# A decoder layer on eight cores: the output bias added to the token rows by GpSimd, and new orders of work

**Trace summary.** One profiled execution on the slowest core, in us unless ns is written; L12 is line 12 of the kernel. 1 busy time (PEld: TensorE's weight loads), 2 busy tenths in 40 slices (PEclk: granted clock), 3 DMA queues, 4 the chain that ended last, 5 costly groups with the idle time before them and its releaser, 6 DMA issues.

```text
span 253.2 us, 4303 instructions; the slowest of 8 cores (243.9 to 253.2 us)
## 1 busy us (share of the span) xinstructions
PE 223.5 (88%) x1779; PEld 160.1 (63%) x1781; DVE 173.8 (69%) x274; ACT 144.3 (57%) x150; POOL 23.8 (9%) x28
## 2 busy tenths in 40 slices
...
GB/s 86 229 344 333 330 153 285 223 153 334 250 179 48 326 294 1 105 68 38 132 1 3 0 3 0 4 53 36 0 127 0 44 1 0 0 3 0 85 83 83
DMA packets 35146, 28.08 MB, mean 111 GB/s; under 512 B 30252, under 2 KB 31148, under 8 KB 33208
## 3 DMA queue, kind: packets, MB, share of 16 engines
...
HBM read 19.36 MB, written 1.05 MB: 81 GB/s over the span
## 4 chain that ended last, share of the span: by engine, by line
PE 30%; DMA 22%; DVE 17%; ACT 13%; SPq 7%; issue 5%; POOL 5%; POOLq 0%; DVEq 0%; ACTq 0%
DMA c_in<-in_ctx 9%; PE psum L647 8%; PE psum L676 6%; DMA up_mem<-in_L_ffn_w_up 5%; PE psum L708 4%; DMA up_mem<-in_L_ffn_w_down 4%; DVE ffn_mem L1106 4%; DVE mneg L1024 3%; DMA ffn_mem<-ffn_mem 3%; POOL kst_in L1147 3%; ACT upT L749 3%; SPq L451 3%; PE psum L522 2%; ACT ffn_mem L716 2%; PE psum L668 2%
## 5 line engine op out<-in xcount | busy, mean ns | idle before, releaser
L1024 DVE TENSOR_REDUCE mneg<-psum 128x4 f32<-128x1024 f32 x32 | 37.7, 1214 | 2.5 <-PE psum L563 2.3
L716 ACT ACTIVATE ffn_mem<-psum 128x1024 f32<-128x1024 f32 (+2 forms) x24 | 20.7, 882 | 23.3 <-PE psum L668 10.1
L522 PE MATMUL psum<-x_mem,w_mem 128*128 128x256 f32 x96 | 25.6, 434 | 3.1 <-DMA w_mem<-in_L_attn_Wk 3.1
L522 PE MATMUL psum<-OT,w_mem 128*128 128x256 f32 x96 | 25.9, 434 | 0.0
L522 PEld LDWEIGHTS psum<-x_mem,w_mem 128*128 128x128 f32 x96 | 20.8, 220 | 7.1 <-issue 3.6
L522 PEld LDWEIGHTS psum<-OT,w_mem 128*128 128x128 f32 x96 | 21.1, 224 | 4.2 <-issue 0.6
L275 PE MATMUL psum<-ident 128*128 128x128 bf16 x219 | 18.1, 223 | 2.7 <-DVE mp L1030 1.4
L563 PE MATMUL psum<-kst,w_mem 96*128 96x256 bf16 x128 | 19.3, 282 | 0.8 <-DVE mp L1030 0.4
L275 PEld LDWEIGHTS psum<-ident 128*128 128x128 bf16 x219 | 14.6, 100 | 8.4 <-issue 3.4
L581 PE MATMUL psum<-w_mem,kst 98*128 98x512 bf16 x64 | 18.4, 383 | 1.6 <-DMA w_mem<-mp 0.7
L1106 DVE TENSOR_TENSOR ffn_mem<-ffn_mem 128x1024 f32<-128x1024 f32 x16 | 18.9, 1220 | 0.1
...
...
## 6 DMA issues: line engine op xcount, KB each, us to landing
...
```

What stands on the lines that cost most here:

```text
L522: mm(region(u, n)[:, e * L:(e + 1) * L], wT[w][:, c, e * P:(e + 1) * P], xT[n][:, c, :], start=c == 0 and e % (BANK // L) == 0, stop=False ...
L716: return nc.scalar.activation(dst, src, ACT.Copy)
L1024: nc.vector.tensor_reduce(mneg[:, i % 2, GQ * g:GQ * (g + 1)], region(u, i).rearrange("p (h t) -> p h t", h=GQ), AX_X, ALU.max, negate=Tru ...
```

**Starting point.**

| what | value |
|---|---|
| median of 3 runs | 256.89 us (254.66 to 257.47) |
| the profiled execution | 254.94 us, slowest span 253.2 us (core 0) |
| spans of the eight cores | 243.9 to 253.2 us |
| TensorE matmul | 223.5 us busy, 88% |
| VectorE | 173.8 us busy, 69% |
| ScalarE | 144.3 us busy, 57% |
| GpSimd | 23.8 us busy, 9% |
| HBM read, written | 19.36 MB, 1.05 MB |

**Computes.**

```python
def attn(x, Wq, bq, Wk, bk, Wv, bv, Wo, bo):          # linear attention, D = 512
    q, k, v = x @ Wq.T + bq, x @ Wk.T + bk, x @ Wv.T + bv
    phi_q, phi_k = elu(q) + 1.0, elu(k) + 1.0
    context = phi_q * cumsum(phi_k * v, axis=1) * 32 ** -0.5
    return context @ Wo.T + bo

def xattn(q, k, v): ...      # 32 query heads, 8 key heads of 16, softmax over 256 context rows, scores / 4
def h_bitlinear(x, w): ...   # Hadamard transform, 8-bit rounding by row, ternary weights by mean |w|
def ffn(x, w_gate, w_up, w_down):                     # 512 -> 2048 -> 512
    return h_bitlinear(silu(h_bitlinear(x, w_gate)) * h_bitlinear(x, w_up), w_down)

x = layernorm(x + attn(x, ...))                       # x (16, 256, 512)
x = layernorm(x + xattn(x, ctx_512, ctx_512))         # ctx_512 (16, 256, 128)
x = layernorm(x + ffn(x, ...))
```

**Change tried.** The bias bo no longer enters the output projection: its four matmuls (two row tiles of two sequences) are gone and the first product with Wo starts the sum. SyncE loads bo, broadcast to 128 partitions, into `att` behind the token rows of sequence 0, and a new GpSimd step `x_bo` adds it to the token rows of each sequence, which VectorE's addition now waits for. The bias rows in `brow` still hold bo. The lists of all engines are new; in SyncE's, among other things, the transposes of the context keys (x_kst) stand later, Wq (l_q), Wo (l_o) and three quarters of the up weights (l_ff.1) stand ahead of the first of them, and the two Hadamard matrices (l_had) stand behind the first load of the down weights. In the list of TensorE the numbers of spare matmuls differ too; of the lists of TensorE and ScalarE only the beginnings are shown, and that of VectorE is left out.

```diff
@@ -169,65 +169,64 @@
 
 
         orders = {
-            "sp": """l_xT.0@0 l_k.0@0 l_k.1@0 l_v@0 l_xT.1@0 l_had@0 l_k.3@0 l_k.2@0 l_xT.0@1 l_ff.0.0@0 l_q@0
-                l_ctx@0 l_ff.0.1@0 l_ff.0.2@0 l_ff.0.3@0 l_xT.1@1 x_kst@0 l_o@0 l_ctx@1 l_x@1 l_ff.1.0@0 l_x@0
-                x_kst@1 l_ff.1.1@0 l_ff.1.2@0 l_ff.1.3@0 x_stack.0.0@0 x_stack.0.1@0 x_stack.1.0@0 x_stack.1.1@0
-                t_load.2.0@0 t_load.2.1@0 t_load.2.2@0 t_load.2.3@0 s_mT@0 x_stack.0.0@1 x_stack.0.1@1 s_mT@1
+            "sp": """l_xT.0@0 l_k.0@0 l_k.1@0 l_v@0 l_k.3@0 l_xT.1@0 l_k.2@0 l_q@0 l_ff.0.0@0 l_ff.0.1@0 l_xT.0@1
+                l_ff.0.2@0 l_ctx@0 l_ff.0.3@0 l_o@0 l_ff.1.0@0 l_x@0 l_ff.1.3@0 l_ctx@1 l_xT.1@1 l_ff.1.2@0 x_kst@0
+                l_ff.1.1@0 l_x@1 x_stack.0.0@0 x_stack.0.1@0 x_stack.1.0@0 x_stack.1.1@0 t_load.2.0@0 l_had@0
+                t_load.2.1@0 t_load.2.2@0 t_load.2.3@0 s_mT@0 x_kst@1 x_stack.0.0@1 x_stack.0.1@1 s_mT@1
...
-            "pe": """x_k.0@0/3 x_k.1@0 x_v.0@0/1 x_v.1@0 x_v.2@0 x_k.2@0 x_v.3@0 x_k.3@0 x_q.0@0/0 x_q.1@0 x_q.2@0
-                x_q.3@0 x_k.0@1/2 x_k.1@1 x_k.2@1 t_sum.0@0/11 x_o.0@0/1 x_o.1@0 x_k.3@1 x_v.0@1/3 x_v.1@1 x_v.2@1
-                x_v.3@1 x_q.0@1/0 x_q.1@1 t_sum.1@0/6 s_max.0@0/2 x_q.2@1 x_q.3@1 s_max.1@0/3 s_max.2@0/2
-                s_max.3@0/1/43 s_max.4@0/0 x_o.0@1/3/1 s_max.5@0/1 s_max.6@0/2 s_max.7@0/0 x_o.1@1 s_mT@0/5/1
...
-            "act": """t_abs.0.0@0 x_k.3@0 t_abs.0.1@0 t_abs.0.2@0 x_q.3@0 t_abs.0.3@0 t_sign.0.0@0 t_sign.0.1@0
-                t_sign.0.2@0 t_sign.0.3@0 t_abs.1.0@0 x_k.3@1 x_s0.0@0 x_s0.1@0 x_s1.0@0 x_s1.1@0 t_abs.1.1@0
-                t_abs.1.2@0 t_abs.1.3@0 x_q.3@1 t_sign.1.0@0 t_sign.1.1@0 t_sign.1.2@0 t_sign.1.3@0 t_abs.2.0@0
-                t_abs.2.1@0 s_mT@0 t_abs.2.2@0 t_abs.2.3@0 x_s0.0@1 s_scores.0@0 s_scores.1@0 x_s0.1@1 x_s1.0@1
...
+            "pe": """x_k.0@0/0 x_k.1@0 x_v.0@0/2 x_v.1@0 x_v.2@0 x_k.2@0 x_k.3@0 x_q.0@0/3 x_q.1@0 x_q.2@0 x_v.3@0
+                x_q.3@0 x_v.0@1/0 x_v.1@1 t_sum.0@0/9 x_o.0@0/1 x_o.1@0 x_k.0@1/3 x_k.1@1 x_k.2@1 x_k.3@1 x_v.2@1
+                x_v.3@1 x_q.0@1/3 x_q.1@1 s_max.0@0/2 t_sum.1@0/5 x_q.2@1 x_q.3@1 s_max.1@0/2 s_max.2@0/0/18
+                s_max.3@0/2 s_max.4@0/1 x_o.0@1/3 s_max.5@0/1 s_max.6@0/2 s_max.7@0/0 x_o.1@1 s_mT@0/9 s_max.0@1/3
+                s_max.1@1/1/33 s_max.2@1/0/16 s_scores.0@0/3 s_scores.1@0/1 s_max.3@1/2 t_sum.2@0/4/3 s_pv.0@0/10
...
+            "act": """x_k.3@0 t_abs.0.0@0 t_abs.0.1@0 t_abs.0.2@0 x_q.3@0 t_abs.0.3@0 t_sign.0.0@0 t_sign.0.1@0
+                t_sign.0.2@0 t_sign.0.3@0 t_abs.1.0@0 x_s0.0@0 x_s0.1@0 x_s1.0@0 x_k.3@1 x_s1.1@0 t_abs.1.1@0
+                t_abs.1.2@0 t_abs.1.3@0 t_sign.1.0@0 x_q.3@1 t_sign.1.1@0 t_sign.1.2@0 t_sign.1.3@0 t_abs.2.0@0
+                t_abs.2.1@0 s_mT@0 t_abs.2.2@0 t_abs.2.3@0 x_s0.0@1 s_scores.0@0 s_scores.1@0 x_s0.1@1 s_pv.0@0
...
-            "pool": """x_prep@0 s_copy@0 x_prep@1 s_copy@1 x_o.1@0 x_pad.0@0 x_pad.1@0 x_pad.0@1 x_pad.1@1 x_o.1@1
-                d_ln@0 d_ln@1 c_dn@0 d_ln@2 c_dn@1 d_ln@3 c_dn@3 c_dn@2""",
...
+            "pool": """s_copy@0 x_prep@0 x_bo@0 x_o.1@0 x_pad.0@0 x_pad.1@0 s_copy@1 x_prep@1 x_bo@1 x_o.1@1
+                x_pad.0@1 x_pad.1@1 d_ln@0 d_ln@1 c_dn@0 d_ln@2 c_dn@1 d_ln@3 c_dn@3 c_dn@2""",
         }
 
         def parsed(entry):
@@ -298,6 +297,8 @@
         tern_made = sem("tern_made")
 
 
+        bo_loaded = sem("bo_loaded")
+        biased = signal("biased", 1)
         x_loaded = [sem(f"x_loaded{n}") for n in range(B)]
         xT_loaded = [[sem(f"xT_loaded{n}{k}") for k in range(2)] for n in range(B)]
         c_loaded = [sem(f"c_loaded{n}") for n in range(B)]
@@ -436,6 +437,8 @@
                 def l_x(self, n):
                     sp.wait_ge(bias_set, BIASES)
                     sp.dma_start(xin[n][:, :, :], x[n].rearrange("(t p) d -> p t d", p=P)).then_inc(x_loaded[n], 16)
+                    if n == 0:
+                        sp.dma_start(att[:, :], bo.rearrange("(o d) -> o d", o=1).broadcast_to([P, D])).then_inc(bo_loaded, 16)
 
                 def l_ff(self, n, m, k):
                     load_ff(m, k)
@@ -545,9 +548,8 @@
                         fill_begins(pe, "O", n)
                         after(pe, ctx_made, n)
                     o = region("O", n)[:, t * D:(t + 1) * D]
-                    mm(o, bsel[:, 3, 0:P], brow[:, :], start=True, stop=False)
                     for c in range(DC):
-                        last = mm(o, phiq[n][:, c, t * P:(t + 1) * P], wT["o"][:, c, :], start=False, stop=c == DC - 1)
+                        last = mm(o, phiq[n][:, c, t * P:(t + 1) * P], wT["o"][:, c, :], start=c == 0, stop=c == DC - 1)
                     if t == LT - 1:
                         fill_ends(last, "O", n)
 
@@ -993,7 +995,7 @@
 
                 def x_o(self, n, t):
                     unit_filled(dve, "O", n)
-                    dve.wait_ge(x_loaded[n], 16)
+                    after(dve, biased, n)
                     rows = xin[n][:, :, :].rearrange("p l d -> p (l d)")
                     nc.vector.tensor_tensor(rows, region("O", n), rows, ALU.add).then_inc(ln1.sem, 1)
                     after(dve, ln1, n, 1)
@@ -1153,7 +1155,7 @@
 
             class Pool:
                 def steps(self):
-                    return {"x_prep": self.x_prep, "x_pad": self.x_pad, "s_copy": self.s_copy, "x_o": self.x_o,
+                    return {"x_prep": self.x_prep, "x_bo": self.x_bo, "x_pad": self.x_pad, "s_copy": self.s_copy, "x_o": self.x_o,
                             "d_ln": self.d_ln, "c_dn": self.c_dn}
 
                 def x_prep(self, n):
@@ -1176,6 +1178,13 @@
                 def x_pad(self, n, t):
                     pool.wait_ge(tern_made, QUARTERS)
                     nc.gpsimd.memset(stk[LT * n + t][:, :, 6:8, :], 0.0).then_inc(pad_made, 1)
+
+                def x_bo(self, n):
+                    pool.wait_ge(x_loaded[n], 16)
+                    pool.wait_ge(bo_loaded, 16)
+                    nc.gpsimd.tensor_tensor(xin[n][:, :, :], xin[n][:, :, :],
+                                            att[:, :].rearrange("p (o d) -> p o d", o=1).broadcast_to([P, LT, D]), ALU.add)\
+                        .then_inc(biased.sem, 1)
 
                 def s_copy(self, n):
```

More of the change, by code:

```diff
@@ new lines, in decoder_layer @@
+            "pe": """x_k.0@0/0 x_k.1@0 x_v.0@0/2 x_v.1@0 x_v.2@0 x_k.2@0 x_k.3@0 x_q.0@0/3 x_q.1@0 x_q.2@0 x_v.3@0
[3 more added lines that the diff above has]
+                s_max.1@1/1/33 s_max.2@1/0/16 s_scores.0@0/3 s_scores.1@0/1 s_max.3@1/2 t_sum.2@0/4/3 s_pv.0@0/10
+                s_max.4@1/1/1 s_scores.2@0/3 s_scores.3@0/0 s_max.5@1/2/1 s_max.6@1/3 s_pv.1@0/7 s_scores.4@0/0/6
+                s_scores.5@0/2 s_scores.6@0/1 s_scores.7@0/3 s_max.7@1/0 s_pv.2@0/8/1 s_mT@1/9 s_max.0@2/0
+                s_max.1@2/1 s_pv.3@0/9 s_max.2@2/3/5 s_max.3@2/0 s_max.4@2/1 s_max.5@2/2/6 s_scores.0@1/3 s_out@0/0/2
+                s_scores.1@1/1 s_scores.2@1/3 s_scores.3@1/2 s_max.6@2/1 s_max.7@2/0 s_scores.4@1/3 s_pv.0@1/8
+                s_pv.1@1/7 s_mT@2/11 s_scores.5@1/2 s_max.0@3/1 s_scores.6@1/0 s_scores.7@1/3 s_max.1@3/2 s_pv.2@1/7
+                s_pv.3@1/6 s_max.2@3/0 d_hT@0/7 s_out@1/3 s_scores.0@2/1 s_scores.1@2/0 d_hx@0/8 s_scores.2@2/1
+                s_max.3@3/3 s_scores.3@2/0 s_pv.0@2/9 s_max.4@3/1/4 d_qx@0/8 s_max.5@3/0 s_max.6@3/3 c_gate.0@0/2
+                c_up.0@0/1 c_gate.1@0/0 d_hT@1/9 c_up.1@0/3 s_scores.4@2/1 d_hx@1/8 s_scores.5@2/0/4 s_scores.6@2/3
+                s_pv.1@2/9 s_scores.7@2/1 s_pv.2@2/8 d_qx@1/11 s_pv.3@2/5 c_gate.0@1/3 c_up.0@1/1 c_gate.1@1/2
+                c_up.1@1/3 c_dT.0@0/1 c_dT.0@1/0 c_dT.1@0/2 c_H.0@0/1 c_H.1@0/3 c_dT.1@1/2 c_Z.0@1/0 c_Z.1@1/2
+                s_out@2/1 s_max.7@3/3/1 c_zT.0@1/0 c_zT.1@1/1 s_mT@3/9 c_H.0@1/3 c_H.1@1/1 s_scores.0@3/0 c_dn@0/8
+                s_scores.1@3/0 s_scores.2@3/3/6 s_scores.3@3/2 s_scores.4@3/1 s_pv.0@3/4 s_pv.1@3/10 s_scores.5@3/2
+                s_scores.6@3/1 c_dn@1/10 d_hT@2/8 s_scores.7@3/0 d_hx@2/11 s_pv.2@3/4 s_pv.3@3/5 d_qx@2/7 s_out@3/3
+                c_gate.0@2/2/4 c_up.0@2/3/2 c_gate.1@2/0 d_hT@3/7/6 d_hx@3/6/8 c_up.1@2/2 d_qx@3/10/6 c_gate.0@3/0
+                c_up.0@3/1 c_gate.1@3/0 c_up.1@3/3 c_dT.0@3/1/4 c_dT.1@3/2 c_Z.0@3/3 c_Z.1@3/0 c_dT.0@2/3/6
+                c_zT.0@3/1 c_zT.1@3/0/2 c_H.0@3/1 c_H.1@3/2 c_dT.1@2/0 c_H.0@2/3 c_H.1@2/1 c_dn@3/9/43 c_dn@2/4/2""",
@@ new lines, in decoder_layer @@
+            "act": """x_k.3@0 t_abs.0.0@0 t_abs.0.1@0 t_abs.0.2@0 x_q.3@0 t_abs.0.3@0 t_sign.0.0@0 t_sign.0.1@0
+                t_sign.0.2@0 t_sign.0.3@0 t_abs.1.0@0 x_s0.0@0 x_s0.1@0 x_s1.0@0 x_k.3@1 x_s1.1@0 t_abs.1.1@0
+                t_abs.1.2@0 t_abs.1.3@0 t_sign.1.0@0 x_q.3@1 t_sign.1.1@0 t_sign.1.2@0 t_sign.1.3@0 t_abs.2.0@0
+                t_abs.2.1@0 s_mT@0 t_abs.2.2@0 t_abs.2.3@0 x_s0.0@1 s_scores.0@0 s_scores.1@0 x_s0.1@1 s_pv.0@0
```

(22 more changed lines are left out.)

6 lines of the change are left out of this document (added).

**Forecast.** The prediction took the kernel around the change as bounded by its feed, SyncE's in-order loads, more than by an engine. TensorE gaps 5.0 + bias matmuls 1.5 = 6.5 us, 4.5 kept: 256.9 - 4.5 = 252.4 us, range 247.0 to 257.5 us.

**After the run.** Change in run time: -2.7%.

| | before | after |
|---|---|---|
| median | 257.18 us (4 runs) | 249.93 us (4 runs, 248.25 to 251.28) |
| ratio, 95% interval | 1 | 0.9729 [0.9674, 0.9785] |
| profiled execution, its slowest span | 254.94 us, 253.2 us | 251.07 us, 249.3 us |
| spans of the eight cores | 243.9 to 253.2 us | 240.7 to 249.3 us |
| GpSimd busy | 23.8 us | 29.3 us |

The kernel became 2.7% faster, 7.0 us by the 256.89 us of the start. The two profiled executions lie only 3.9 us apart, and the means of their eight spans 5.5 us (249.3 and 243.8 us); what the traces explain is these 5.5 us.

What follows compares the result with a forecast made beforehand.

Steps and rivals of the forecast that it cites:

- Forecast of faster, 252.4 us: Whole kernel: 256.9 - 4.5 = 252.4 us, range 247.0 to 257.5 us; chance of faster by over 1% 0.64.
- Removing the bias matmuls: Output projection on TensorE: four bias matmuls of 0.38 us go, 1.5 us in all, from an engine that partly waits there.
- The size of the add: GpSimd: two added adds of 128x1024, 2.7 us each if they scale from 0.67 us for 128x256.
- The order of the loads: SyncE's list: Wo, token rows and three up-weight quarters precede the first transpose; up weights should land some 6 us earlier.
- The reason named: SyncE issues loads in order; key transposes behind context loads, followed until 25.4 us and for 7.44 us, delay the up weights.
- TensorE's 5.0 us of gaps before 70 us: TensorE, busy 12.42 of 14 and 16.57 of 20 us: gaps of about 5.0 us, the most winnable besides the bias matmuls.
- a third of the sum is taken off: After 70 us: early work still queues at VectorE and ScalarE, so 4.5 of the 6.5 us are kept.
- The row of 28.73 us busy of 30: Later stretch: VectorE busy 28.73 and ScalarE 29.21 of 30 us, so work arriving early was expected to queue.
- The up sign now stands ahead of the query exponential: ScalarE's list: first up sign ahead of the second query exponential lets ScalarE start its sums earlier; no separate size given.
- The rival, a late add and late key transposes, 260 us: Add waits for late rows, second key transpose delays second-sequence maxima: loses 4.5 us and 3 more; slower by over 1% 0.12.
- the add slows VectorE's passes: Part of the rival: GpSimd's add, after waiting for late rows, slows VectorE's passes while it runs; no separate size given.

**Why the prediction was right, and where it was off.**

The main cause of the outcome is the new order of work, not the bias: with the new lists alone and the bias still added by matmuls the kernel took 0.9713 of the time before [0.9621, 0.9804], against 0.9729 with the whole change. The bias change by itself, under the old lists, made the kernel 2.25% slower. The new order acts in two places, in the means of the eight cores. TensorE's idle time from 36 to 70 us falls from 6.8 to 2.5 us, with loads that land earlier, and VectorE's from 70 to 110 us falls from 4.7 to 1.0 us. It takes loads and compute lists together: with the new loads and old compute lists the two idle times are 5.0 and 4.8 us, with the new compute lists and old loads 7.3 and 3.8 us.

- **Forecast of faster, 252.4 us.** The direction and the range held (249.93 us); the gain was 7.0 us and not 4.5 us. In the mean of the cores of the profiled executions the last addition starts 5.5 us earlier. No trace shows the rest of the 7.0 us.
- **Removing the bias matmuls is worth up to 1.5 us.** Nothing of this term showed. With the matmuls put back the ratio was no worse (0.9713 against 0.9729), though the intervals of about 1% would hide 1.5 us. GpSimd's add takes the place of the matmuls in front of the output sum, and it waits for bo. On core 3 of the kernel after the load of bo is on the chain for 30.99 us, the add runs from 46.51 us for 2.36 us, and VectorE's output sum had waited 5.66 us when it began at 48.98 us. On four of the eight cores that sum waits for the add. In the mean over the cores it starts at 46.6 us, against 45.9 us with the matmuls. The size of the add was well estimated: 2.7 us from a smaller one, 2.36 and 2.81 us measured.
- **The order of the loads is the larger part, and the up weights land some 6 us earlier.** Both held. With the new lists of SyncE and GpSimd, the old compute lists and one load of columns kept early, the median span was 5.6 us shorter (247.8 against 253.4 us). The reason named, SyncE waiting in order behind a transpose, fits: the token rows land 6.5 us earlier (41.3 instead of 47.8 us), the last quarter of the up weights 8.0 us earlier (55.7 instead of 63.7 us, means of the cores), and the first output sum is 2.4 us earlier. But the sum of the last quarter starts only 3.1 us earlier (63.7 instead of 66.8 us), and on core 5 at 62.69 instead of 64.61 us. The rows of core 5 after, and then before, show why: after, ScalarE takes the quarters back to back without waiting, so that it is ScalarE and no longer the load that sets the pace.

```profile
58.90 1.89 ACT L744 ACTIVATE upT<-up_mem 128x2048 fp8e4<-128x2048 f32 x1
60.79 1.89 ACT L744 ACTIVATE upT<-up_mem 128x2048 fp8e4<-128x2048 f32 x1
62.69 1.89 ACT L744 ACTIVATE upT<-up_mem 128x2048 fp8e4<-128x2048 f32 x1
```
```profile
64.61 1.91 ACT L742 ACTIVATE upT<-up_mem 128x2048 fp8e4<-128x2048 f32 x1 [0.69 <-DMA up_mem<-in_L_ffn_w_up]
```

- **At most TensorE's 5.0 us of gaps before 70 us can be won, and a third of the sum is taken off because VectorE and ScalarE are nearly full later.** The first half held. TensorE's idle time from 36 to 70 us fell by 4.3 us in the mean of the cores, and the transposed maxima of the first tile start 4.5 us earlier. The slowest core of each run does not show it (busy for 11.72 of 14 and 16.81 of 20 us on core 3 after, 12.42 and 16.57 on core 0 before), since these are different cores. The second half is the step that missed. Work that arrived early did not merely queue, for VectorE had room: it was idle for 4.7 us from 70 to 110 us before, and 1.0 us after. Of the 4.7 us, 4.0 us ended with a product of TensorE and 0.6 us with a pass of ScalarE. The row of 28.73 us busy of 30 on one core hid it: on another core VectorE was busy for 16.91 of 20 us there. That 4.5 us were kept, and 4.5 us stand at the first transposed maxima, is partly luck: the third taken off was not worked out, and the 1.5 us of the bias in the sum did not show.
- **What keeps VectorE full was mentioned but not priced.** The up sign now stands ahead of the query exponential in ScalarE's list. With these two steps exchanged back and nothing else, the stretch between the transposed maxima of the first two tiles went from 18.2 to 20.7 us, and a gain of 4.1 us was left in the median span where the new lists alone gave 8.4 us on another chip; by the times 2.0% was left of 2.7%. The sign frees the place of the up weights, so the down weights load earlier and their last sum starts 5.9 us earlier on the core shown (87.29 against 93.18 us). In the kernel after VectorE waits for ScalarE on no core from 70 to 110 us, and for 1.7 us in the mean with the two steps exchanged. TensorE's granted clock from 90 to 110 us went with it (1.00 after, 0.87 with the steps exchanged, 0.94 before), and its share of the 2.5 us was not tested.
- **The rival, a late add and late key transposes, 260 us.** Under the old lists the first half of it is what happened: on core 3 the add began only at 51.17 us, when bo had landed, and the kernel took 2.25% more. The new order of loads put the token rows and bo ahead of the first transpose. That the add slows VectorE's passes does not show: on core 5 the second add ran from 59.38 to 62.20 us, and two passes beside it took 1.21 and 1.23 us, against 1.21 and 1.22 us before. The last part did not come about either: with the second key transpose moved back behind the first maxima, the time from the maxima of tile 1 to the last addition is 134.2 us, 134.5 us before.
- **Something that was not foreseen** is that the two groups of changes need each other. The new list of SyncE with all other lists old took 7.25% more, since TensorE stood 11.4 us in front of a projection whose columns now landed late. The new compute lists with the old loads gave 2.8 us.

What stays open: how the rest of the 8.4 us divides between the order ahead of the first transposed maxima and behind it. With the new lists up to that point and the old order of the compute engines behind it, 4.1 us of gain were left and the stretch to the second transposed maxima took 20.4 us. But the new order behind it, with an old order ahead, took 20.8 us for that stretch and gave no more than the old order there. Each of these runs is one arrangement, on different chips. How much is VectorE's own new order and how much that of ScalarE or TensorE was not tested apart from the one exchange.
